# Row maxima of attention scores: a reduction over all keys, or half the keys plus the relu of a difference

## The chip, the core and the metric

The kernel runs on one core of a Trainium2 chip. The core has TensorE (PE, matrix products into PSUM), VectorE (DVE), ScalarE (ACT), GpSimd (POOL) and SyncE (SP, which here only issues DMA transfers). The metric is the device time of one execution in microseconds. Lower is better.

## The reference, cut to what matters

The input has 4 sequences of 1024 tokens and 128 channels. After a layer norm two branches are computed and joined:

```
xn = layernorm(x)                                  # x: (4, 1024, 128)
s  = linear_attention_with_segments(xn)            # 16 heads of 8 channels, segments of 32 tokens
# the other branch, with its softmax attention:
q, k, v = split(layernorm(xn) @ w_qkv + b_qkv)     # 16 heads of 8
scores  = einsum('bqhd,bkhd->bhqk', q, k) / sqrt(8)
attn    = softmax(scores, axis=-1)                 # all 1024 keys, no mask
y = xn + (attn @ v) @ w_o + b_o
y = y + mixture_of_8_experts_top2(layernorm(y))
out = x + s * silu(y)
```

The change concerns the softmax. It needs the maximum over 1024 keys for each query and head. A maximum needs no order: max(a, b) = b + relu(a - b), and q·k1 - q·k2 = q·(k1 - k2).

## The kernel before, in words

The whole kernel is one static order of steps, `PLAN`, which all engines walk through, each doing its own part of a step. The numbers of `SCORES_AT`, `MAXIMA_AT` and the other tables (lines 91 to 122) place each step on a scale on which one **unit** is 8 slots long. A unit is one pair of heads of one sequence: 8 pairs times 4 sequences give 32 units, and 8 more follow that have no scores. `placed()` (line 177) sorts all steps by these numbers. `head()` (line 149) lists what comes before unit 0. Each engine executes its instructions strictly in this order, so an instruction that waits holds up all that stands behind it on its engine.

Within unit u:

- `scores` (line 1281): PE multiplies keys by queries, 128 keys by 512 queries and head at a time, into three PSUM banks. ACT takes the exponential of each (line 818) into `ebuf`: 32 ACTIVATEs of 128x512 per unit. The maximum is subtracted inside the product: three rows of `qs` hold it, as three bf16 parts.
- `weigh` (line 1292): PE multiplies the exponentials by the values, summed over the keys into one PSUM bank. ACT copies it out once per unit (`SUMMED`, line 829), and DVE divides (`SUMS`).
- `MAXIMUM` for the pair of the next unit: 16 steps, one for each of 8 tiles of 128 queries and each of 2 halves of the keys. PE makes 2 products of 128x512, one for each head, into two PSUM banks, and DVE reduces the 128x1024 to two columns of `mx` (line 1091). `SPLIT` (`split_maxima`, line 980) joins the two halves into `mtop` and cuts it into three bf16 parts, `TURN` transposes it, ACT copies it to `mrows` (line 833), and SP writes it into the rows of `qs` (`LOAD_ROWS`, line 568), for which the next unit's first scores wait.
- `LOAD_PAIR` (line 555): SP loads queries and keys of a pair, each value as products of three bf16 parts, from a DRAM scratch into one of `BUFS` = 4 buffers `qs` and `ks`. They get there through `CUT` (POOL, line 735, which cuts 512 columns into bf16 parts in four operations) and `WRITE_PARTS` (SP, line 548).
- `NORMS`, `TURN_X`, `QUERIES`, `KEYS`, `VALUE` prepare half a sequence each, ahead of its turn. From unit 8 on the linear attention of one tile of 128 tokens goes along with each unit (`LINEAR_AT`: `PROJECTED`, `PREFIX0`, `RETRIEVE0` and so on, on all engines). The routing of a sequence's tokens (`ROUTE_AT`) follows its last unit and covers two units (8 and 9, 16 and 17, 24 and 25), and its experts (`EXPERTS_AT`: products with 512 KB of weights for each of 23 slots) cover the following six.

PSUM has 8 banks: three for scores, one for the sum, and a **ring** of four for all else. `allotted()` (line 237) gives each step one or two neighbouring banks in the order of the plan, and PE waits until the last reader of these banks is done. `MAXIMUM` takes two.

```
need(engine, sem, n)     # wait until sem >= n
FREED[stage]             # the semaphore that the reader of a stage's bank raises
READER[stage]            # "D": DVE reads the bank, "A": ACT
```

Of the kernel before, what the change touches and what calls it, by code (L numbers as in the profile page):

```python
# [5 lines left out]
BF16 = mybir.dt.bfloat16  # L6
I32 = mybir.dt.int32
U32 = mybir.dt.uint32
ALU = mybir.AluOpType
# [19 lines left out]
MASKED = -1e30  # L29
SCORE_BANKS = 3  # L30
# [8 lines left out]
BUFS = 4  # L39
# [7 lines left out]
MAXIMA = 2 * TILES  # L47
# [6 lines left out]
(SCORES, WEIGH, SUMMED, SUMS, MAXIMUM, SPLIT, TURN, LOAD_PAIR, LOAD_ROWS, VALUES) = (  # L54
    "scores", "weigh", "summed", "sums", "maximum", "split", "turn", "load_pair", "load_rows", "values")
# [20 lines left out]
READER = {SETUP: "D", MAXIMUM: "D", TURN: "A", SUMS: "D", TURN_X: "D", QUERIES: "D", KEYS: "D", VALUE: "D",  # L76
# [4 lines left out]
DOUBLE = (MAXIMUM, PREFIX0, PREFIX1, RETRIEVE0, RETRIEVE1, TURN_ON, MIX, TURN_Z, TURN_EW, BIAS2)  # L81
FREED = {SETUP: "bank_read", MAXIMUM: "max_read", TURN: "mrows_ready", SUMS: "on_ready", TURN_X: "hT_ready",
# [8 lines left out]
SCORES_AT = ((-0.050, 0.286), (0.424, 0.641), (1.162, 1.688), (2.258, 2.797), (3.206, 4.651), (5.072, 5.180),  # L91
    (5.335, 5.994), (6.117, 6.270))
WEIGH_AT = (0.733, 1.969, 3.308, 3.435, 5.333, 6.043, 6.584, 6.932)
# [3 lines left out]
SUMMED_AT = 7.637  # L97
SUMS_AT = 8.075
LINEAR_AT = ((SCALED, -3.543), (NORMED, -0.462), (PROJECTED, 0.563), (PRODUCTS, 0.996), (MEANS, 2.431), (SEGMENTS,
    3.575), (WEIGHTS, 4.749), (PREFIX0, 4.789), (GATES, 6.144), (PREFIX1, 4.848), (NUMERATOR, 6.584), (STATES,  # L100
    6.148), (RETRIEVE0, 6.767), (RETRIEVE1, 6.861), (RETRIEVED, 7.361), (AVERAGED, 7.106), (DIVIDED, 8.584),
    (OUTPUT, 9.242))

ROUTE_AT = ((SHIFT, 0, -1.555), (TURN_ON, 0, 0.727), (MIX, 0, 1.192), (NORM2, 0, 1.320), (NORM2, 1, 2.052), (NORM2,
    2, 3.727), (NORM2, 3, 5.267), (NORM2, 4, 6.052), (NORM2, 5, 6.394), (NORM2, 6, 6.669), (NORM2, 7, 6.773),
    (TURN_Z, 0, 7.716), (LOGITS, 0, 8.275), (TOP, 0, 9.055), (TOP, 1, 9.548), (RANKS, 0, 10.730), (OWNERS, 0,
    11.978), (SCATTER, 0, 12.087), (SCATTER, 1, 12.567), (SCATTER, 2, 12.946), (SCATTER, 3, 13.235), (PICK, 0,
    13.235), (TURN_EW, 0, 13.773), (BIAS2, 0, 15.630))
EXPERTS_AT = (16.419, 17.237, 17.530, 17.972, 18.548, 18.827, 22.448, 22.548, 22.985, 23.462, 25.639, 26.351,
# [1387 lines left out]
```

## Time and profile before

| | |
|---|---|
| median of 3 runs | 1650.38 us (1645.82 to 1652.8) |
| profiled execution | 1651.64 us, of which span from first to last instruction 1649.9 us |
| PE busy | 1284.8 us, 78% |
| DVE busy | 1205.7 us, 73% |
| ACT busy | 780.6 us, 47% |
| POOL busy | 540.9 us, 33% |
| mean granted TensorE clock | 0.871 |

A "busy" time is the union of an engine's instructions. A row of a group of instructions has its count, busy time and the mean duration of one (neighbouring instructions overlap, so busy time over count is the pitch, a little less than the mean). Behind the second bar it has the time in which the engine stood idle before them, with what ended most of it.

The stretches of the run by the clock of the span: 0 to 103 us setup, the first sequence's preparation and the maxima of unit 0; to 361 us units 0 to 8, of which only the last has linear attention beside it; to 1372 us units 9 to 31 with linear attention, routing and experts; then to 1650 us what the last sequence has left, without scores. A unit ends with the copy of its sum by ACT (line 829): at 128.1 us for unit 0 and at 1371.9 us for unit 31.

### The profile page before, as it was taken

The numbers are of one execution on the slowest core, as the hardware profiler recorded it, in microseconds if no ns is written. First come the engines' busy times: TensorE is split into PE (matmuls) and PEld (weight loads), VectorE is DVE, ScalarE is ACT, GpSimd is POOL, SyncE is SP. The second block draws the span as 40 slices with busy tenths as digits, with TensorE's granted clock in tenths as the row PEclk, the third lists the DMA queues.
The fourth block names the chain that finished last, engine by engine and source line by source line (L and its number), as shares of the span: only waits on it lengthen the run. The fifth ranks groups of instructions, "written<-read, shape, count | busy, mean of one in ns | idle before, by whom it ended". The sixth has DMA issues, their size and how long they took to land.

```text
span 1649.9 us, 24253 instructions
## 1 busy us (share of the span) xinstructions
PE 1284.8 (78%) x7825; PEld 609.3 (37%) x7825; DVE 1205.7 (73%) x2712; ACT 780.6 (47%) x1857; POOL 540.9 (33%) x667
## 2 busy tenths in 40 slices
PE   2268888877998999777989999768999994567760
PEld 1011212233444444333444444233444452446650
DVE  3478898888887877888878877988777745833433
ACT  0036565743555666433656566424666662023320
POOL 5300102115241423526132423536222226553335
PEclk9568899987899999877899999867999998578885
DMA  2300012000323232102242321102222121034321
GB/s 66 102 10 21 13 53 65 20 11 26 94 83 111 57 107 68 50 11 61 74 116 75 96 86 49 45 10 90 85 66 86 60 62 40 23 106 121 96 80 33
DMA packets 131761, 104.32 MB, mean 63 GB/s; under 512 B 12419, under 2 KB 111668, under 8 KB 131636
## 3 DMA queue, kind: packets, MB, share of 16 engines
q1 hardware_dynamic: 127540, 94.37, 19.7%
q0 software_dynamic: 4096, 8.40, 1.7%
q8 instruction: 64, 1.05, 0.3%
q14 instruction: 61, 0.50, 0.1%
HBM read 75.85 MB, written 26.48 MB: 62 GB/s over the span
## 4 chain that ended last, share of the span: by engine, by line
PE 41%; DVE 32%; POOL 6%; issue 6%; DMA 6%; ACT 5%; SPq 4%; POOLq 0%; DVEq 0%; ACTq 0%
PE psum L1271 39%; DVE mx L1091 14%; DMA w_buf<-in_L_ffn_W_dram 3%; ACT ebuf L818 2%; POOL y_rows L718 2%; DMA qs<-mrows 1%; ACT hid L845 1%; SPq L552 1%; DVE prod L968 1%; DVE prodr L968 1%; POOL z_rows L707 1%; DVE den L1155 1%; POOL parts L733 1%; DVE rtmp L919 1%; DMA qk_parts<-parts 1%
## 5 line engine op out<-in xcount | busy, mean ns | idle before, releaser
L1091 DVE TENSOR_REDUCE mx<-psum 128x2 f32<-128x1024 f32 x512 | 611.7, 1220 | 124.1 <-PE psum L1271 117.7
L818 ACT ACTIVATE ebuf<-psum 128x512 f32<-128x512 f32 x1024 | 544.5, 605 | 320.7 <-PE psum L1271 317.6
L1271 PE MATMUL psum<-ks,qs 48*128 48x512 bf16 x1024 | 231.9, 424 | 87.2 <-DVE mx L1091 33.0
L1271 PE MATMUL psum<-ebuf,vbuf 128*32 128x512 f32 x2048 | 298.7, 661 | 0.0
L1271 PE MATMUL psum<-qs,ks 51*128 51x512 bf16 x1024 | 254.0, 413 | 34.3 <-ACT ebuf L818 17.9
L1271 PEld LDWEIGHTS psum<-qs,ks 51*128 51x128 bf16 x1024 | 64.8, 95 | 257.8 <-ACT ebuf L818 165.8
L845 ACT ACTIVATE hid<-psum,b_tile 128x128 f32<-128x128 f32 x368 | 104.9, 368 | 99.7 <-PE psum L1271 99.7
L765 POOL TENSOR_TENSOR tree<-prod 128x512 f32<-128x512 f32 x32 | 40.6, 1268 | 339.5 <-DVE prod L968 339.4
L1271 PE MATMUL psum<-ht,w_buf 128*128 128x128 f32 x736 | 111.6, 299 | 28.3 <-DMA w_buf<-in_L_ffn_W_dram 23.5
L1271 PEld LDWEIGHTS psum<-ks,qs 48*128 48x128 bf16 x1024 | 52.6, 95 | 204.5 <-DVE mx L1091 94.9
L1271 PEld LDWEIGHTS psum<-ht,w_buf 128*128 128x128 f32 x736 | 97.1, 205 | 50.8 <-issue 31.8
L765 POOL TENSOR_TENSOR tree<-prodr 128x512 f32<-128x512 f32 x32 | 40.5, 1265 | 193.8 <-DVE prodr L968 193.8
L1271 PE MATMUL psum<-pv,tri 128*128 128x288 f32 x256 | 90.3, 443 | 16.6 <-POOL pv L760 6.8
L1271 PE MATMUL psum<-w_buf,hid 128*128 128x128 f32 x736 | 94.7, 283 | 0.2
L1271 PEld LDWEIGHTS psum<-w_buf,hid 128*128 128x128 f32 x736 | 88.3, 196 | 9.3 <-issue 5.0
L727 POOL COPY vbuf<-v_all 128x64 f32<-128x64 f32 x64 | 13.2, 239 | 203.3 <-ACT ot L829 203.3
L751 POOL TENSOR_SCALAR qk_min<-qk_exp 128x256 f32<-128x256 f32 x32 | 27.4, 855 | 158.6 <-ACT v_t L863 158.6
L1271 PEld LDWEIGHTS psum<-ebuf,vbuf 128*32 128x32 f32 x2048 | 42.7, 112 | 89.3 <-issue 63.4
L707 POOL DMA_INDIRECT z_rows<-z,row_at x64 | 63.9, 998 | 31.7 <-issue 18.3
L1271 PE MATMUL psum<-state,last_seg 128*128 128x288 f32 x224 | 73.7, 411 | 0.0
L968 DVE TENSOR_TENSOR prodr<-psum,pqk 128x512 f32<-128x512 f32 x64 | 42.3, 688 | 41.9 <-PE psum L1271 41.6
L718 POOL DMA_INDIRECT y_rows<-y_rows_dram,row_at x64 | 61.0, 954 | 28.7 <-issue 28.2
(227 smaller groups left out, 1762.3 us busy)
## 6 DMA issues: line engine op xcount, KB each, us to landing
w_buf<-in_L_ffn_W_dram SPq DMA_DIRECT2D x184, 256.0 KB, 3.0
qk_parts<-parts SPq DMA_DIRECT2D x96, 128.0 KB, 2.4
qs<-qk_parts SPq DMA_DIRECT2D x64, 96.0 KB, 2.3
ks<-qk_parts SPq DMA_DIRECT2D x64, 96.0 KB, 2.3
rows_in<-z_rows SPq DMA_DIRECT2D x44, 128.0 KB, 2.1
y_rows_dram<-rows_out SPq DMA_DIRECT2D x44, 128.0 KB, 1.8
xin<-in_L_attn_x_dram SPq DMA_DIRECT2D x8, 256.0 KB, 2.6
fin<-in_L_attn_x_dram SPq DMA_DIRECT2D x4, 512.0 KB
```

The costliest lines, as they stand in the source:

```text
L552: sp.dma_start(scratch[w, b * H:(b + 1) * H, slot * DK:(slot + 1) * DK, half * HALF:(half + 1) * HALF], parts[:, w, part, :]).then_inc(par ...
L707: pool.indirect_dma_start(out=z_dram[:, :], out_offset=bass.IndirectOffsetOnAxis(ap=row_at[:, b % 2, k, t:t + 1], axis=0), in_=z2[:, t, :] ...
L718: pool.indirect_dma_start(out=y_rows[:, k, t, :], out_offset=None, in_=y_dram[0:SLOTS * P, :], in_offset=bass.IndirectOffsetOnAxis(ap=row_ ...
L733: return pool.tensor_tensor(dst, src, zero_col[:, :].broadcast_to([P, HALF]), ALU.add)
L751: pool.tensor_scalar(qk_min[:, :], qk_exp[:, :], 1.0, None, ALU.min).then_inc(qkmin_ready, 1)
L765: pool.tensor_tensor(tree[:, :, :, :], s4[:, :, 0:4, :], s4[:, :, 4:8, :], ALU.add).then_inc(tree_step, 1)
L818: act.activation(ebuf[:, g % 2, 2 * half + hd, :], score[n % SCORE_BANKS][:, :], ACT.Exp, scale=ATT_SCALE).then_inc(exp_done, 1)
L845: ins = act.activation(hid[i % HID_BUFS][:, c, :], bank[:, c * P:(c + 1) * P], ACT.Relu, bias=b1_tile[:, b % 2, n, c:c + 1])
L919: link(nc.vector.tensor_tensor(c, c, src, ALU.mult))
L968: return nc.vector.tensor_tensor(dst[:, h0 * 64:(h0 + 8) * 64].rearrange("p (h k v) -> p h k v", k=DK, v=DK), bank[:, 0:2 * HALF].rearrang ...
L1091: nc.vector.tensor_reduce(mx[:, j % 2, :, j // 2], bank[:, 0:2 * HALF].rearrange("p (a n) -> p a n", a=2), X_AXIS, ALU.max).then_inc(freed ...
L1271: return pe.matmul(dst, lhsT, rhs, start=first, stop=last, **kw)
```

## The change

- There are 8 tiles of maxima per pair and no longer 16 halves. For each, the new step `DIFFER` makes the products of the queries with k1 - k2 (the difference of the first and second half of the keys; two products of 128x512 into two ring banks), and **ACT** takes their relu into the SBUF tile `diff` (128x1024, one buffer only: it waits for the `MAXIMUM` before it). `MAXIMUM` makes the two products with one half of the keys, and **DVE** adds `diff` and takes the maximum, with one `tensor_tensor_reduce` of 128x512 for each head.
- The key differences: for every second half of a sequence POOL subtracts the halves and cuts the result (`CUT` 2, five operations), SP writes it (`WRITE_PARTS` 2, six transfers), and each `LOAD_PAIR` has two more transfers of 48 rows by 512.
- `BUFS` falls from 4 to 3, and `LOAD_PAIR` waits for one unit later than before. Some setup tiles share memory with others, and the tree of sums on POOL works in place.
- `SPLIT` loses the operation that joined the halves.
- All tables of places in the plan have new numbers.

```diff
-BUFS = 4
+BUFS = 3
-MAXIMA = 2 * TILES
+MAXIMA = TILES
-MAXIMA_AT = (-1.738, -0.206, 0.361, 0.493, 0.716, 1.179, 1.705, 2.292, 2.807, 3.263, 3.375, 3.893, 5.080, 5.097,
-    5.341, 5.909)
-PAIR_AT = ((LOAD_PAIR, 2.539), (VALUES, -0.344), (SPLIT, 5.964), (TURN, 6.468), (LOAD_ROWS, 7.161))
+DIFFER_AT = (-1.108, 0.231, 0.992, 2.089, 2.859, 4.304, 4.983, 5.410)
+MAXIMA_AT = (-0.468, 0.517, 1.137, 2.394, 4.198, 4.532, 5.048, 5.805)
+PAIR_AT = ((LOAD_PAIR, 3.356), (VALUES, -1.294), (SPLIT, 5.946), (TURN, 6.652), (LOAD_ROWS, 6.977))
-LINEAR_AT = ((SCALED, -3.543), (NORMED, -0.462), (PROJECTED, 0.563), (PRODUCTS, 0.996), (MEANS, 2.431), (SEGMENTS,
+LINEAR_AT = ((SCALED, -5.968), (NORMED, -3.995), (PROJECTED, 0.510), (PRODUCTS, 1.651), (MEANS, 0.975), (SEGMENTS,
...
-AHEAD_AT = ((TURN_X, 9.042), (QUERIES, 10.953), (CUT, 10.875), (KEYS, 11.430), (CUT, 10.937), (VALUE, 11.580),
-    (WRITE_PARTS, 9.916), (WRITE_PARTS, 11.873))
+AHEAD_AT = ((TURN_X, 8.890), (QUERIES, 10.006), (CUT, 10.413), (KEYS, 10.737), (CUT, 11.116), (VALUE, 14.539),
+    (WRITE_PARTS, 8.485), (WRITE_PARTS, 11.455), (CUT, 12.284), (WRITE_PARTS, 13.536))
...
             def load_pair(pi):
...
-                need(sp, o_out, pi - 3)
+                sp.wait_ge(parts_out[2], WRITES * (pi // PAIRS + 1))
+                need(sp, o_out, pi - 2)
...
+                for hd in range(2):
+                    sp.dma_start(ks[r][64 * hd:64 * hd + QK_ROWS, T:T + HALF], scratch_d[pi * 2 + hd])\
+                        .then_inc(pair_loaded[r], 16)
...
             def cut(w, hp):
...
+                whole = (qk_f[:, 0, :], qk_f[:, 1 + hp % 2, :], qk_r[:, :])[w]
+                if w == 2:
+                    pool.wait_ge(parts_ready[1], hp + 1)
+                    pool.tensor_tensor(whole, qk_f[:, 2, :], qk_f[:, 1, :], ALU.subtract).then_inc(parts_step, 1)
...
+                elif stage == DIFFER:
+                    bank = job.take(act)
+                    need(act, freed["max_read"], MAXIMA * i + j)
+                    act.activation(diff[:, :, :], bank[:, 0:2 * HALF].rearrange("p (a n) -> p a n", a=2), ACT.Relu)\
+                        .then_inc(freed["diff_read"], 1)
...
-                link(nc.vector.tensor_tensor(mtop[:, :, :], mx[:, 0], mx[:, 1], ALU.max))
...
                 elif stage == MAXIMUM:
                     bank = job.take(dve)
-                    nc.vector.tensor_reduce(mx[:, j % 2, :, j // 2], bank[:, 0:2 * HALF].rearrange("p (a n) -> p a n", a=2), X_AXIS,
-                                            ALU.max).then_inc(freed["max_read"], 1)
+                    dve.wait_ge(freed["diff_read"], MAXIMA * i + j + 1)
+                    for hd in range(2):
+                        ins = nc.vector.tensor_tensor_reduce(diff[:, hd, :], bank[:, hd * HALF:(hd + 1) * HALF],
+                                                             diff[:, hd, :], 1.0, LOWEST, ALU.add, ALU.max,
+                                                             mtop[:, hd, j:j + 1])
+                    ins.then_inc(freed["max_read"], 1)
...
+                elif stage in (DIFFER, MAXIMUM):
+                    r, at = i % BUFS, T if stage == DIFFER else 0
+                    if stage == DIFFER and j == 0:
+                        pe.wait_ge(pair_loaded[r], 96 * (i // BUFS + 1))
                     for hd in range(2):
                         rows = slice(64 * hd, 64 * hd + QK_ROWS)
...
+                        ins = mm(bank[:, hd * HALF:(hd + 1) * HALF], qs[r][rows, j * P:(j + 1) * P],
+                                 ks[r][rows, at:at + HALF])
```

## Rows read from the trace of the kernel before

**Rows 1.** Busy times by stretch of the run (start and end, then length)
```profile
core 0: us, PE busy (x) PEld busy (x) DVE busy (x) ACT busy (x) POOL busy (x), PEclk, DMA share, GB/s
0.00:95.00 95.00, 24.95 (x77) 11.44 (x77) 46.24 (x139) 0.00 (x0) 35.43 (x95) 0.74 0.26 73
128.00:361.00 233.00, 193.18 (x1163) 51.23 (x1159) 200.97 (x408) 142.49 (x284) 29.38 (x40) 0.92 0.11 32
361.00:780.00 419.00, 360.90 (x2186) 167.13 (x2187) 346.89 (x795) 215.44 (x509) 156.77 (x177) 0.88 0.22 64
780.00:1142.00 362.00, 312.54 (x1957) 146.77 (x1956) 300.62 (x664) 195.07 (x466) 131.16 (x149) 0.91 0.24 70
1142.00:1372.00 230.00, 215.84 (x1456) 106.89 (x1454) 159.71 (x303) 151.55 (x375) 58.78 (x74) 0.98 0.26 76
1372.00:1650.00 278.00, 152.00 (x862) 120.63 (x862) 128.31 (x375) 57.98 (x193) 129.38 (x134) 0.75 0.25 71
```

**Rows 2.** Busy times of single units, columns as above: units 3, 7, 11, 15 to 17, 28
```profile
182.00:216.00 34.00, 28.66 (x149) 7.62 (x149) 28.66 (x65) 17.16 (x35) 9.19 (x10) 0.81 0.24 67
297.00:321.00 24.00, 20.61 (x137) 5.17 (x135) 20.75 (x30) 17.01 (x35) 2.73 (x3) 1.00 0.06 18
464.00:511.00 47.00, 41.28 (x261) 20.16 (x258) 35.93 (x79) 25.38 (x63) 17.43 (x20) 0.93 0.36 104
632.00:669.00 37.00, 35.48 (x245) 17.57 (x243) 28.60 (x53) 23.75 (x57) 13.23 (x16) 1.00 0.18 53
669.00:716.00 47.00, 34.82 (x198) 12.81 (x197) 43.04 (x112) 21.80 (x45) 21.30 (x25) 0.85 0.17 49
716.00:780.00 64.00, 48.26 (x233) 21.02 (x234) 55.98 (x135) 21.21 (x47) 32.37 (x32) 0.68 0.09 27
1225.00:1261.00 36.00, 34.26 (x239) 16.88 (x238) 28.34 (x52) 24.13 (x60) 7.71 (x11) 1.00 0.29 86
```

**Rows 3.** The costliest groups of instructions, of the whole run
```profile
L1091 DVE TENSOR_REDUCE mx<-psum 128x2 f32<-128x1024 f32 x512 | 611.7, 1220 | 124.1 <-PE psum L1271 117.7
L818 ACT ACTIVATE ebuf<-psum 128x512 f32<-128x512 f32 x1024 | 544.5, 605 | 320.7 <-PE psum L1271 317.6
L1271 PE MATMUL psum<-ks,qs 48*128 48x512 bf16 x1024 | 231.9, 424 | 87.2 <-DVE mx L1091 33.0
```

**Rows 4.** Groups of instructions on DVE, shapes kept apart
```profile
L968 DVE TENSOR_TENSOR prodr<-psum,pqk 128x512 f32<-128x512 f32 x64 | 42.3, 688 | 41.9 <-PE psum L1271 41.6
L983 DVE TENSOR_TENSOR mtop<-mx 128x16 f32<-128x16 f32 x32 | 9.8, 307 | 1.6
L1217 DVE MATCH_VALUE_LOAD idx<-top,logit 128x8 f32 x32 | 2.4, 74 | 0.0
L1163 DVE TENSOR_TENSOR xout<-psum,xs_all 128x128 f32<-128x128 f32 x32 | 9.1, 284 | 19.6 <-PE psum L1271 19.4
```

**Rows 5.** The scalar_tensor_tensor of line 1257, by its line: its shortest, median and longest
```profile
L1257 DVE SCALAR_TENSOR_TENSOR acc<-y_rows,w_top,acc x64: 340/351/2071, 676.2 to 1628.8; 128x128 f32<-128x128 f32 x64
```

**Rows 6.** Groups of instructions on ACT
```profile
L877 ACT ACTIVATE h2T<-psum 128x1024 f32<-128x1024 f32 x4 | 4.1, 1023 | 2.8 <-PE psum L1450 2.8
L845 ACT ACTIVATE hid<-psum,b_tile 128x128 f32<-128x128 f32 x368 | 104.9, 368 | 99.7 <-PE psum L1271 99.7
L833 ACT ACT_TABLE_LOAD x1 | 1.3, 1283 | 97.8 <-PE psum L1343 97.8
```

**Rows 7.** Instructions in order of time, ACT, in unit 7 (start, length)
```profile
298.46 4.03 ACT L818 ACTIVATE ebuf<-psum 128x512 f32<-128x512 f32 x8 [1.11 <-PE psum L1271]
303.09 2.07 ACT L818 ACTIVATE ebuf<-psum 128x512 f32<-128x512 f32 x4 [0.60 <-PE psum L1271]
```

**Rows 8.** The chain that ended last, in order of time, before unit 0
```profile
64.19 1.16 POOL qk_r L741
...
65.42 1.05 POOL parts L733
...
66.53 1.16 POOL parts L745
67.71 0.52 SPq L552
...
68.91 0.61 SPq L552
...
70.86 2.35 DMA qk_parts<-parts
...
73.64 0.42 SPq L562
...
74.57 2.27 DMA ks<-qk_parts
...
77.63 18.20 DVE mx L1091 x16
```

**Rows 9.** SP's own waits, of the whole run (total, times, longest)
```profile
SPq L552 <- POOL parts L745: 105.7, 10, 15.6
```

More of the change, by code:

```diff
@@ L29 @@
 MASKED = -1e30
+LOWEST = -3e38
 SCORE_BANKS = 3
@@ L46 @@
 UNITS = B * PAIRS
-MAXIMA = 2 * TILES
+MAXIMA = TILES
 SLOTS = 2 * TILES + EXPERTS - 1
 SLOT_PAIRS = (SLOTS + 1) // 2
-(SCORES, WEIGH, SUMMED, SUMS, MAXIMUM, SPLIT, TURN, LOAD_PAIR, LOAD_ROWS, VALUES) = (
-    "scores", "weigh", "summed", "sums", "maximum", "split", "turn", "load_pair", "load_rows", "values")
+(SCORES, WEIGH, SUMMED, SUMS, DIFFER, MAXIMUM, SPLIT, TURN, LOAD_PAIR, LOAD_ROWS, VALUES) = (
+    "scores", "weigh", "summed", "sums", "differ", "maximum", "split", "turn", "load_pair", "load_rows", "values")
 (SCALED, NORMED, PROJECTED, PRODUCTS, MEANS, SEGMENTS, WEIGHTS, GATES, PREFIX0, PREFIX1, STATES, RETRIEVE0, RETRIEVE1,
@@ L73 @@
 SETUP, UNIT = "setup", "unit"
-READER = {SETUP: "D", MAXIMUM: "D", TURN: "A", SUMS: "D", TURN_X: "D", QUERIES: "D", KEYS: "D", VALUE: "D",
+READER = {SETUP: "D", DIFFER: "A", MAXIMUM: "D", TURN: "A", SUMS: "D", TURN_X: "D", QUERIES: "D", KEYS: "D", VALUE: "D",
           NORMED: "A", PROJECTED: "A", MEANS: "D", SEGMENTS: "D", GATES: "A", PREFIX0: "D", PREFIX1: "D", STATES: "D",
@@ L165, in head @@
         yield (WRITE_PARTS, 1, hp)
+        if hp % 2:
+            yield (CUT, 2, hp)
+            yield (WRITE_PARTS, 2, hp)
         yield (UNIT, 0, 0)
@@ L170, in head @@
     for m in range(MAXIMA):
+        yield (DIFFER, 0, m)
         yield (MAXIMUM, 0, m)
@@ L230, in placed @@
                     seen[stage] = w + 1
+                    if w == 2 and half == 0:
+                        continue
                     yield at + step, ((stage, w, hp) if stage in (CUT, WRITE_PARTS) else (stage, hp, 0))
@@ L392, in program @@
         qs = [sb(f"qs{i}", [P, T], BF16) for i in range(BUFS)]
-        ks = [sb(f"ks{i}", [P, T], BF16) for i in range(BUFS)]
+        ks = [sb(f"ks{i}", [P, T + HALF], BF16) for i in range(BUFS)]
         vbuf = [sb(f"vbuf{i}", [P, TILES, 2, 32]) for i in range(2)]
-        mx = sb("mx", [P, 2, 2, TILES])
+        diff = sb("diff", [P, 2, HALF])
         mtop = sb("mtop", [P, 2, TILES])
@@ L544, in _ @@
         def _(sp):
-            PARTS = (Q_PARTS, K_PARTS)
+            PARTS = (Q_PARTS, K_PARTS, K_PARTS)
             WRITES = 16 * len(Q_PARTS)
             def write_parts(w, hp):
-                sp.wait_ge(parts_ready[w], hp + 1)
                 b, half = hp // 2, hp % 2
+                sp.wait_ge(parts_ready[w], hp + 1 if w < 2 else b + 1)
                 for slot, part in enumerate(PARTS[w]):
-                    sp.dma_start(scratch[w, b * H:(b + 1) * H, slot * DK:(slot + 1) * DK, half * HALF:(half + 1) * HALF],
-                                 parts[:, w, part, :]).then_inc(parts_out[w], 16)
+                    rows = slice(slot * DK, (slot + 1) * DK)
+                    to = (scratch[w, b * H:(b + 1) * H, rows, half * HALF:(half + 1) * HALF] if w < 2 else
+                          scratch_d[b * H:(b + 1) * H, rows, :])
+                    sp.dma_start(to, parts[:, w, part, :]).then_inc(parts_out[w], 16)
             def load_pair(pi):
```

99 lines of the change are left out of this document (47 added, 52 removed), and 8 rows, old and new, of the table EXPERTS_AT.

## The prediction, made before the changed kernel ran

> **What bounds the kernel now.** I first cut the run into stretches [rows 1] and then looked at single units [rows 2]; the page's totals hide the differences. In each row, put the busy times of PE, DVE and ACT beside the length of the stretch, and then read the granted clock.
>
> Three kinds of unit appear. With experts beside the scores, PE is the bound: in unit 15 it is busy for 35.48 of 37 us and in unit 28 for 34.26 of 36, at a granted clock of 1.00, that is 2.4 GHz, while DVE has 28 to 29 us [rows 2]. In units with routing, DVE is the bound: 43.04 of 47 us in unit 16 and 55.98 of 64 in unit 17. There PE waits so much that its clock is 0.85 and 0.68 on average, a mixture of the two levels, and its work takes longer for it [rows 2]. In the early units without linear attention nothing is full: in unit 7 PE has 20.61, DVE 20.75 and ACT 17.01 of 24 us, and the three take turns [rows 2]. In the last 278 us there are no scores at all, and before unit 0 the 16 reductions stand alone in the chain for 18.20 us [rows 1, 8].
>
> The changed operation is the largest on DVE: 512 reductions, 611.7 us of busy time, so 1.195 us each [rows 3]. ACT has nothing to do in much of the time: 320.7 us of idle before its exponentials, nearly all of it waiting for PE [rows 3].
>
> **Part 1: DVE.** 16 reductions per pair go, 16 x 1.195 = 19.1 us. 16 `tensor_tensor_reduce` of 128x512 come, one operand from PSUM and one from SBUF. No row shows this operation. Nearest below is the tensor_tensor of the same size with the same kinds of operands, 42.3 / 64 = 0.66 us of pitch [rows 4]. A reducing form may have a second, small instruction for its result; a small one of that sort on DVE takes 0.074 us [rows 4]. So I take 0.73, and 16 x 0.73 = 11.7 us. The upper end comes from the operation with three operands of 128x128: 0.340 us at its shortest against 0.284 for a tensor_tensor that reads PSUM [rows 4, 5]. With an estimated 0.08 us fixed part in it, 128 columns cost 0.26, two nanoseconds each, and 512 of them would take about 1.14 us. `SPLIT` loses one operation, 9.8 / 32 = 0.3 us [rows 4]. Per pair DVE saves 19.1 - 11.7 + 0.3 = 7.7 us, 246 us in all; with the bounds 8.9 down to 1.2 per pair.
>
> The Trainium skill, "Vector Engine (DVE) Microarchitecture Reference", section "Points that are easy to get wrong", says that an operation of this family with two fp32 sources in SBUF runs at half throughput. By that rule the row of the three-operand operation is explained, and the new one would escape, since one source is in PSUM; the trace cannot show the latter.
>
> **Part 2: ACT.** 8 relus of 128x1024 per pair come. The copy of this size from PSUM takes 1.023 us [rows 6]; exponentials have 0.605 as their mean but run at a pitch of 4.03 / 8 = 0.50 [rows 3, 7], so I take off 0.09 and have 0.93, that is 7.5 us per pair and 240 us in all. There is no price for changing functions: 368 relus and 1024 exponentials share one table load in the whole run [rows 3, 6]. In unit 7 ACT goes from 17.0 to 24.5 us in a unit of 24; in unit 15 from 23.8 to 31.3 of 37; in unit 17 from 21.2 to 28.7 of 64 [rows 2].
>
> The Trainium skill, "ScalarE: Activation LUTs", section "Rules for kernel authors", says that relu and max belong on VectorE and not on ScalarE. It speaks against this change, but gives bf16 from SBUF as its case; for fp32 from PSUM this trace has ACT at 1.02 us for 1024 columns [rows 6] and DVE at 1.22 [rows 3], so the measurement takes ACT's side. By the rule the sum would come out with no gain, as in the second rival.
>
> **Part 3: PE.** The 1024 products of queries and keys stay 1024, of the same shape, 231.9 us [rows 3]. Nothing is saved, except by a higher clock.
>
> **Part 4: the new order of waits.** The relu of a tile waits for the `MAXIMUM` of the tile before it (one `diff`), and DVE waits for the relu. Behind the relu on ACT stand the exponentials, and for those PE. Before, the maxima could not hold up an exponential except through PE. A tile costs 0.93 + 1.46 us and two handovers of some 0.05, so 2.5 us; 8 tiles take 20 us, which fits into each unit but fills most of the 24 us of an early one. By the numbers of the plan, four of the seven relus behind a maximum follow it by less than half a slot (0.47, 0.11, 0.45, 0.36), which in unit 7 is under 1.5 us. Such a relu can wait up to 1.4 us. Most of it falls into ACT's idle time where there is any; I charge 0.5 us to each of the ten PE-bound units.
>
> **Part 5: before unit 0.** Here nothing hides anything. The chain runs through POOL's last operation (end 67.7), SP's six issues of 0.6 us and the landing of the last, and the loads with their landing [rows 8]. POOL's five more operations, 1.0 to 1.2 us each, put 5.6 us between, behind which the same six issues and landing follow; the earlier writes are issued meanwhile. Two more load issues per pair add 0.8 us [rows 8]. The first product comes 6.4 us later. The maxima take 8 x 2.5 = 20.3 us instead of 18.2 [rows 8]. Together +8.5 us (bounds 5 and 18, the latter with the slow form of the reduction).
>
> **Part 6: moved steps and transfers.** In the later sequences POOL's 5.6 us and SP's six issues come once per sequence, and POOL is busy for 59 to 157 us of stretches of 230 to 419 [rows 1]: nothing. If POOL were late, its products would wait; bound 6 us in each of three sequences. `WRITE_PARTS` 0 stands 1.5 slots ahead of `QUERIES`, before 1.0, so SP waits some 2 us longer with expert loads and row writes behind it. SP waited so 10 times before, 105.7 us in all [rows 9], off the chain mostly; I take 0, bound 2 us in each of six halves. `LOAD_PAIR` waits for the unit just ended and is issued 3.4 slots after it, more than 3 slots ahead of use: nothing; without this cover a landing of 2.3 us [rows 8]. The linear steps `SCALED` and `NORMED` move ahead by 2.5 to 3.5 slots, `OUTPUT` back by 1.5; I take 0, bounds -10 and +10, which also holds for the last 278 us.
>
> **The sum**, against the profiled execution (1651.6 us; the median of the runs is 1650.4, 0.1% less).
> - Units 1, 2, 4, 6, 7 (27.7, 25.7, 25.0, 24.4 and 24.6 us, 127 in all): ACT at 24.5 to 25 us now leads and needs some room: 26.5 us each, +5.
> - Units 3 and 5 (34.4 and 31.5): DVE goes from 28.7 to 21, and ACT has 24.7; PE's clock of 0.81 rises with fewer pauses [rows 2]. 29 and 28 us: -9. Unit 8 (39.5) loses 4.5.
> - The five routing units 9, 16, 17, 24, 25: DVE leads before and after, 7.7 us less each: -38.5.
> - Seven units like 11 (41.28 of 47 us, clock 0.93 [rows 2]), where PE leads with DVE close behind: 2 us each for fewer pauses: -14.
> - Eleven units like 15 and 28: PE was full: 0, and +5 for part 4.
> - Before unit 0: +8.5. Last stretch: 0.
>
> Sum: 5 - 9 - 4.5 - 38.5 - 14 + 5 + 8.5 = -47.5. 1651.6 - 47.5 = 1604 for a profiled execution, **1603 us** as the median. So of 246 us taken from DVE a fifth is seen. Chance 0.47.
>
> **Rivals.**
> 1. *PE gets its clock back.* At full clock PE's work in the 362 us of units 18 to 25 is about 0.91 x 312.5 = 284 us [rows 1]. If each such eight units came to 330 us, gaining 31 in each eight instead of 18, and the early units to 24.5, the sum is near 1552. For it: clocks of 0.68 and 0.85 in the very units that DVE frees [rows 2]. Against: the routing is a chain of small linked DVE steps that stays. Chance 0.14.
> 2. *ACT becomes the bound next to PE.* With 31 of 37 us on ACT and 35.5 on PE, in strict order, the full units lose 1.7 us more (17 of them) and the early ones 1.5 (5): +37, so 1640. For it: no unit ran above 96% of its leading engine before. Against: ACT's idle time [rows 3]. Chance 0.15.
> 3. *Slower: exponentials held up by DVE.* The mechanism is that of part 4: a relu waits in front of exponentials for a DVE busy with linear attention or routing. 256 relus at 0.35 us on the path are +90: about 1693. It decides from 0.19 us per relu (48 / 256). For it: the four close places in the plan, and DVE's three-operand steps of up to 2.07 us [rows 5]. Against: PE waits for exponentials only through three banks, and ACT has slack. Chance 0.17.
> 4. *The reduction runs at the slow rate* (1.14 us): DVE saves 1.2 us per pair, ACT still gains 7.5, a tile takes 3.4 us. Then routing units give 6 instead of 38.5 us, the start costs 8 more, units 3, 5 and 8 and the seven mixed ones give nothing, and the early units lose 1.5 more: near 1680. Chance 0.07.
>
> **Range.** From 1548, to take in rival 1, to 1675, with bounds of parts 5 and 6 and rival 2; rival 3 and the upper part of rival 4 are outside, with about 0.2. About 0.5% can be told from no change, so faster is below 1642: the forecast, rival 1 and over half of rival 2, 0.69. Within 0.5%: 0.11. Slower: rivals 3 and 4 less what ends near 1650, 0.20.
>
> **What the profile after would show.** DVE busy near 960 us (of it 374 in the new operation, 0.73 us each in pitch) and ACT near 1020; 256 relus of 1.02 us. Routing units shorter by 7 to 8 us with a higher clock; units like 15 and 28 unchanged within 1 us; early units at 26 to 27 us with ACT over 90% busy; the first exponential 8 us later. Wrong would be: ACT waiting for DVE before its relus for more than 50 us in all; PE waiting longer for exponentials than before; full units that change by several us, which would mean that PE wasn't their bound; or a different length of the last stretch, which only the new order can cause.

## The result, and the profile after

The changed kernel takes 1642.9 us (median of 10 runs, 1636.1 to 1648.2) against 1651.3 for the kernel before: ratio 0.9944, 95% interval 0.9921 to 0.9967. It is faster by about 8 us; 1603 was forecast. The profiled execution is a quick one of its kind, 1636.4 us with a span of 1634.6, so the comparison of the two traces shows 15.3 us, 7 more than the medians. Times of the experiments were taken in four sittings, in which the kernel before had medians from 1645.7 to 1651.2 us; so each run is given with its ratio to the kernel before in its own sitting, and a difference between runs of different sittings is good to some 5 us.

The page of the changed kernel: busy time of each engine with its share of the span, and the costliest groups.

```profile
PE 1301.1 (80%) x7825; PEld 610.3 (37%) x7825; DVE 905.6 (55%) x3192; ACT 1014.4 (62%) x2113; POOL 565.2 (35%) x684
...
L833 ACT ACTIVATE ebuf<-psum 128x512 f32<-128x512 f32 x1024 | 550.4, 609 | 159.8 <-PE psum L1298 158.4
L1116 DVE CUSTOM_DVE_ANT_0 diff<-psum,diff 128x512 f32<-128x512 f32 x512 | 333.2, 688 | 356.9 <-PE psum L1298 238.5
L848 ACT ACTIVATE diff<-psum 128x1024 f32<-128x1024 f32 x256 | 264.0, 1031 | 99.7 <-PE psum L1298 73.7
L1298 PE MATMUL psum<-ks,qs 48*128 48x512 bf16 x1024 | 225.0, 419 | 98.5 <-DMA ks<-kd_parts 22.7
```

The new operations cost what the rows of before had suggested: 688 ns for the combined reduction, as the tensor_tensor of its size [rows 4], and 1031 ns for the relu, as the copy of its size [rows 6]. DVE's busy time fell by 300 us, not by the 246 that were forecast: with the second instruction running beside the next reduction, the 512 new ones keep DVE busy for 335.3 us, 0.655 each and not 0.73. ACT's rose by 234. A quarter less work on the engine that was at 73% gave half a percent of time. ACT's idle time ahead of its exponentials halved from 320.7 [rows 3] to 159.8 us.

Busy times of single units of the changed kernel, with the columns of [rows 1]: units 3, 7, 11, 15, 16, 17 and 28, the answers to [rows 2].

```profile
196.80:228.10 31.30, 26.20 (x149) 6.93 (x149) 18.59 (x70) 25.04 (x44) 9.17 (x10) 0.89 0.28 76
316.80:344.30 27.50, 22.53 (x135) 5.39 (x135) 12.33 (x45) 24.85 (x44) 2.73 (x3) 0.94 0.07 19
475.80:518.20 42.40, 40.26 (x267) 19.83 (x265) 27.55 (x95) 33.23 (x71) 17.85 (x20) 1.00 0.43 118
645.00:688.80 43.80, 36.26 (x222) 15.60 (x222) 22.43 (x73) 29.98 (x63) 18.99 (x21) 0.92 0.19 53
688.80:735.80 47.00, 39.72 (x207) 14.16 (x209) 39.03 (x130) 28.87 (x54) 16.89 (x20) 0.79 0.12 34
735.80:788.10 52.30, 42.93 (x225) 19.38 (x223) 40.48 (x137) 28.24 (x53) 32.58 (x31) 0.76 0.12 41
1217.40:1256.30 38.90, 36.16 (x241) 16.92 (x237) 19.43 (x69) 31.56 (x69) 9.02 (x12) 1.00 0.28 81
```

Read the third number (DVE) and the fourth (ACT) against the length. In unit 7 ACT is busy for 24.85 of 27.5 us, where it had 17.01 of 24 [rows 2]. Unit 17 has lost 11 us; DVE needs 40 there and no longer 56. The new operation and the lost one of `SPLIT` save 8.9 us in a unit (276.4 + 9.8 over 32 units), so the rest are steps of DVE that moved or ran quicker. Unit 28 was full of PE's work at full clock before and is 2.6 us longer now.

All units, put together by the kinds of the prediction. Each number is a sum of differences between the starts of the copies that end the units, in us; the runs e2 to e12 are those of the next section. The kinds are listed by unit number; "mixed" are those like unit 11, "full" those like units 15 and 28.

| | before | after | e2 new places only | e3 DVE short | e11 ACT load | e12 both loads | e4 relus short | e5 two buffers |
|---|---|---|---|---|---|---|---|---|
| to the end of unit 0 | 128.1 | 142.8 | 128.5 | 119.4 | 128.6 | 121.3 | 134.2 | 137.0 |
| early units 1, 2, 4, 6, 7 | 127.3 | 138.7 | 141.4 | 128.6 | 145.0 | 143.5 | 128.9 | 141.4 |
| units 3, 5, 8 | 105.4 | 105.9 | 106.1 | 100.3 | 105.8 | 102.1 | 107.0 | 100.9 |
| routing 9, 16, 17, 24, 25 | 279.1 | 237.4 | 263.6 | 250.3 | 277.5 | 252.7 | 234.3 | 228.3 |
| mixed 10, 11, 13, 18, 19, 21, 26 | 317.3 | 311.1 | 324.3 | 305.1 | 322.7 | 315.4 | 315.1 | 310.6 |
| full 12, 14, 15, 20, 22, 23, 27 to 31 | 414.6 | 433.2 | 437.9 | 402.6 | 428.2 | 422.4 | 424.1 | 431.7 |
| last stretch | 278.0 | 265.4 | 267.0 | 281.4 | 278.7 | 278.5 | 266.9 | 267.6 |
| span | 1649.9 | 1634.6 | 1668.9 | 1587.7 | 1686.5 | 1635.9 | 1610.5 | 1617.5 |

Each column is one execution, and not every row of it is equally firm. The plans of the runs e6 and e14 below are those of the kernel before up to the end of units 30 and 25. Yet the same early units took 127.3, 134.3 and 126.6 us in the three traces, and the same routing units 279.1, 273.7 and 281.5; in the slower of the early ones PE's granted clock was lower, 0.89 against 0.96 from 196.8 to 321 us. So differences below 8 us in these two rows say little. Units 3, 5 and 8 agreed within 2 us (105.4, 103.8, 103.5), the full units up to 30 within 1 us in two traces (381.2, 380.1), and the start (128.1, 126.8, 128.2) too.

### The profile page after: what moved, and what is told of

The parts are those of the page before. It is cut to its first block, busy times and chain, and to the rows that moved or that the text cites. A ratio compares the mean times of both kernels' runs of the same rounds, so it can differ in the third digit from the quotient of the medians.

```text
span 1634.6 us, 25608 instructions
## 1 busy us (share of the span) xinstructions
PE 1301.1 (80%) x7825; PEld 610.3 (37%) x7825; DVE 905.6 (55%) x3192; ACT 1014.4 (62%) x2113; POOL 565.2 (35%) x684
## 4 chain that ended last, share of the span: by engine, by line
PE 47%; DVE 13%; ACT 12%; POOL 9%; issue 8%; DMA 6%; SPq 5%; POOLq 0%; DVEq 0%; ACTq 0%
PE psum L1298 44%; ACT ebuf L833 5%; DVE diff L1116 5%; ACT diff L848 4%; POOL z_rows L717 3%; DMA w_buf<-in_L_ffn_W_dram 3%; SPq L560 2%; POOL y_rows L728 2%; DMA qs<-mrows 2%; ACT hid L865 1%; POOL parts L743 1%; PE psum L1387 1%; SPq L579 1%; DVE z L1221 1%; DMA qk_parts<-parts 1%
## 5 line engine op out<-in xcount | busy, mean ns | idle before, releaser
L833 ACT ACTIVATE ebuf<-psum 128x512 f32<-128x512 f32 x1024 | 550.4, 609 | 159.8 <-PE psum L1298 158.4
L1116 DVE CUSTOM_DVE_ANT_0 diff<-psum,diff 128x512 f32<-128x512 f32 x512 | 333.2, 688 | 356.9 <-PE psum L1298 238.5
L848 ACT ACTIVATE diff<-psum 128x1024 f32<-128x1024 f32 x256 | 264.0, 1031 | 99.7 <-PE psum L1298 73.7
L1298 PE MATMUL psum<-ks,qs 48*128 48x512 bf16 x1024 | 225.0, 419 | 98.5 <-DMA ks<-kd_parts 22.7
L781 POOL TENSOR_TENSOR prod<-prod 128x512 f32<-128x512 f32 x32 | 40.8, 1274 | 347.8 <-DVE prod L988 347.7
L1298 PE MATMUL psum<-ht,w_buf 128*128 128x128 f32 x736 | 113.3, 301 | 33.6 <-DMA w_buf<-in_L_ffn_W_dram 24.9
L717 POOL DMA_INDIRECT z_rows<-z,row_at x64 | 66.0, 1031 | 27.8 <-issue 18.3
L988 DVE TENSOR_TENSOR prod<-psum,pqk 128x512 f32<-128x512 f32 x64 | 43.7, 683 | 57.5 <-PE psum L1298 57.5
```

The source lines that it names most:

```text
L717: pool.indirect_dma_start(out=z_dram[:, :], out_offset=bass.IndirectOffsetOnAxis(ap=row_at[:, b % 2, k, t:t + 1], axis=0), in_=z2[:, t, :] ...
L781: pool.tensor_tensor(s4[:, :, 0:4, :], s4[:, :, 0:4, :], s4[:, :, 4:8, :], ALU.add).then_inc(tree_step, 1)
L833: act.activation(ebuf[:, g % 2, 2 * half + hd, :], score[n % SCORE_BANKS][:, :], ACT.Exp, scale=ATT_SCALE).then_inc(exp_done, 1)
L848: act.activation(diff[:, :, :], bank[:, 0:2 * HALF].rearrange("p (a n) -> p a n", a=2), ACT.Relu)\
L988: return nc.vector.tensor_tensor(dst[:, h0 * 64:(h0 + 8) * 64].rearrange("p (h k v) -> p h k v", k=DK, v=DK), bank[:, 0:2 * HALF].rearrang ...
L1116: ins = nc.vector.tensor_tensor_reduce(diff[:, hd, :], bank[:, hd * HALF:(hd + 1) * HALF], diff[:, hd, :], 1.0, LOWEST, ALU.add, ALU.max, ...
```

## The experiments

My theory after the comparison was: between unit 0 and unit 31 the mechanism pays nothing, because ACT is nearly as full as PE now, and the gain is that of moved steps. The rivals were that the added waits between ACT and DVE take the gain back, and that DVE's time had never been worth much.

**The places alone.** Both halves of the change were run without each other: e1 is the new mechanism with the old tables of places, e2 the old mechanism with the new tables.

```diff
 e1 (changed kernel)
-DIFFER_AT = (-1.108, 0.231, ...)
-MAXIMA_AT = (-0.468, 0.517, ...)
+DIFFER_AT = (-1.738, 0.361, ...)    # every second old place of a half
+MAXIMA_AT = (-0.206, 0.493, ...)    # and those between
 (all other tables: those of the kernel before)
 e2 (kernel before)
-MAXIMA_AT = (-1.738, -0.206, ...)
+MAXIMA_AT = (-1.108, -0.468, 0.231, 0.517, ...)
 (all other tables: those of the changed kernel)
```

> The changed kernel with the tables of places of the kernel before; the differences and maxima take the old places of the 16 halves in turn, and the added cut and write keep their new ones. Theory (the new mechanism pays nothing between units 0 and 31 because ACT is nearly as full as PE; what the changed kernel gains, 12.5 us, comes from the last stretch, whose steps were only moved): 1655 to 1675 us, with a last stretch near 278 us. Rival (the mechanism itself pays, the places add little): 1635 to 1650 us.

> The kernel before, with its 16 reductions and four pair buffers, but with the new tables; the reductions stand at the 16 places of the differences and maxima. Theory (the moved steps give the gain): 1630 to 1645 us, with a last stretch near 265 us. Rival (the new places suit only the new engine loads): 1655 us or more, even if the last stretch is short.

e1 took 1728.9 us (ratio 1.048, 1.045 to 1.050), e2 1677.9 (1.019, 1.016 to 1.021). Neither theory held. e1 lies above both of its ranges, and e2 came out as its rival had it: the new places suit only the new loads. Each is slower than both kernels: places and mechanism belong together. The new mechanism in the old order loses 78 us, and the new places in the old kernel make full and early units longer by 37 us while routing units and last stretch gain 26. So no part of the result can be put down to "the mechanism" or "the moves" by simple subtraction.

**What DVE's time is worth, and what ACT's.** e3 takes time from DVE and changes nothing else; e4 takes the relus' time out of the changed kernel.

```diff
 e3 (kernel before; maxima over part of the keys)
-bank[:, 0:2 * HALF].rearrange("p (a n) -> p a n", a=2), X_AXIS, ALU.max
+bank[:, 0:2 * HALF].rearrange("p (a n) -> p a n", a=2)[:, :, 0:288], X_AXIS, ALU.max
 e4 (changed kernel)
-act.activation(diff[:, :, :], bank[...], ACT.Relu)
+act.activation(diff[:, 0, 0:64]..., bank[...][:, :, 0:32], ACT.Relu)
-tensor_tensor_reduce(diff[:, hd, :], bank[...], diff[:, hd, :], ...)
+tensor_tensor_reduce(bank[...], bank[...], diff[:, 0, :], ...)
 (the rest of diff is set to zero once)
```

> The kernel before, its reductions cut to 2x288 of 2x512 columns, so the maxima are taken over part of the keys. This takes about 7.4 us per pair from DVE, as the change does, and adds nothing to ACT and no wait. My price of DVE's time in the prediction: routing units 7 to 8 us shorter each, 1590 to 1605 us in all. Rival (PE's order and clock bound the run, DVE's time is hardly worth anything): 1630 us or more.

> The changed kernel with relus of 2x32 columns in place of 2x512 (0.7 us less on ACT each, 180 us in all); the reductions read fixed zeros for the rest, so the maxima cover mainly half of the keys, and write back to their PSUM bank. Theory (ACT's added work takes the gain back): 1585 to 1605 us, the early units back to 24 or 25 us. Rival (the waits between ACT and DVE or the order take it back, whatever the relu's length): 1630 us or more.

e3: 1588.3 us (0.9615, 0.958 to 0.965). DVE's busy time falls by 223 us, and the run by 62, just above my price (46 to 61 us). It comes in other places than I had thought: the routing units give 29 us, 4.4 to 7.0 each; the full units give 12, so they weren't held by PE alone; the early ones give nothing. e4: 1598.7 us (0.968, 0.966 to 0.971), 44 less than the changed kernel for 186 us less on ACT, and the early units are back at 128.9. The edit isn't quite clean: the reductions write to PSUM there and take 714 ns in place of 688, so DVE is busy for 21 us more. So DVE's relief is worth about what I had thought, and something on ACT's side eats it.

**Waits or load?** e7 and e8 shorten the combined reductions, alone and with the relus; e5 gives the relu two buffers, in bf16 so that both fit, and it need not wait for the maximum before.

```diff
 e7, e8 (changed kernel; maxima over part of the keys)
-tensor_tensor_reduce(diff[:, hd, :], bank[:, hd * HALF:(hd + 1) * HALF], diff[:, hd, :], ...)
+tensor_tensor_reduce(diff[:, hd, 0:32], bank[:, hd * HALF:hd * HALF + 32], diff[:, hd, 0:32], ...)
 e8 also
-act.activation(diff[:, :, :], bank[...], ACT.Relu)
+act.activation(diff[:, :, 0:32], bank[...][:, :, 0:32], ACT.Relu)
 e5 (changed kernel)
-diff = sb("diff", [P, 2, HALF])
+diff = sb("diff", [P, 2, 2, HALF], BF16)
-need(act, freed["max_read"], MAXIMA * i + j)
+need(act, freed["max_read"], MAXIMA * i + j - 1)
 (relu and reductions use diff[:, j % 2])
```

> The changed kernel, DVE's combined reductions cut to 32 of 512 columns each (0.5 us less each, 256 us in all); the maxima cover part of the keys. Theory (ACT and PE are the bounds, DVE is at 55%): 1625 to 1640 us, of it 7 us before unit 0. Rival (DVE's chain of relu and maximum still binds): 1600 us or less.

> The changed kernel with both the relus (2x32 columns) and the reductions (32 columns) cut: PE's work and the order alone are left. Theory: 1575 to 1590 us, little under the run with short relus alone (1599), since what is left is PE and the order. Rival (ACT and DVE each hold PE up by themselves): 1560 us or less.

> The changed kernel with two buffers for the relu's result (in bf16, so that both fit; same instructions and places). The relu of a tile no longer waits for the maximum just before it. Theory (ACT's busy time is what costs): within 8 us of the changed kernel's 1643, since ACT waited for DVE only 24.6 us in all before its relus; before unit 0 the tiles can overlap, 8 x (2.57 - 1.4) = up to 9 us less. Rival 3 of the prediction (exponentials held up behind a relu that waits for DVE): 1615 us or less.

e7: 1588.2 us (0.964). With DVE at 55% busy I expected little, and 55 us went (51 by the ratios) for 246 us of DVE's time: the theory's second half, that ACT and PE are the bounds and DVE isn't, fell. e8: 1543.7 us (0.936), as the rival of that run had it: 99 us below the changed kernel, about the sum of 44 and 55. e5: 1619.3 us (0.982, 0.979 to 0.985), between the theory (within 8 us of 1643) and the rival (1615 or less), nearer to the rival. The second buffer is worth 24 us, or 20 by the ratios. The two traces differ by 17.1: 5.8 before the end of unit 0, 5.0 in units 3, 5 and 8, 9.1 in routing units, but only 1.5 in the full ones. The relus and reductions last as long in bf16 (1037 and 688 ns), so it isn't their length. That the trace of the changed kernel lists so little of this wait (the last line below: total, times and longest) was what misled me:

```profile
DVE diff L1116 <- ACT diff L848: 115.8, 87, 24.9
...
ACT diff L848 <- DVE mtop L1116: 24.6, 26, 1.6
```

In e5 the relus' wait for DVE is gone from the list, and DVE's wait for the relu is 91.3 us in place of 115.8 (24.8 and 24.9 of these are the one wait before the first reduction). The sum of the two lines falls by 49 us for 24 us of run.

**The load without the chain.** The decisive pair: e11 is the kernel before with 8 relus per pair that nobody waits for (POOL's sums work in place to make room), e12 has the short reductions of e3 as well. So e12 carries both shifted loads, in the old order, without the change's waits, its start or its places.

```diff
 e11, e12 (kernel before; e12 with the edit of e3)
+                if stage == MAXIMUM and j % 2:
+                    n = TILES * i + j // 2
+                    need(act, dump_step, n)
+                    act.activation(dump[...], ident[:, :].unsqueeze(1).broadcast_to([P, TILES, P]), ACT.Relu)\
+                        .then_inc(dump_step, 1)
 ...
 (POOL: tree and tree2 go, the sums are written over their source)
```

> The kernel before plus 8 relus of 128x1024 per pair on ACT, from a constant in SBUF into a tile that nobody reads, each at every second maximum; ACT waits for nothing new and nobody waits for them (the sums on POOL work in place to make room). Theory (ACT has slack in the old order, the load alone costs little): 1655 to 1670 us. Rival (ACT's load costs what it costs in the changed kernel, 44 us, in any order): 1690 us or more.

> Both engine loads of the change without its chain: the kernel before with reductions of 2x288 columns and the 8 unread relus of 128x1024 per pair. Theory: the gain of the short reductions (62 us) stays for the most part, 1595 to 1615 us, and so the rest of what the change lacks (1643) is its chain of relu and maximum, its start and its places. Rival (ACT's load takes the gain back by itself): 1630 us or more.

e11: 1688.4 us (1.025, 1.021 to 1.029): 41 us for 225 us of work on an engine that was busy 47% of the time, in the old order, and with no new wait. The theory is out by 18 us or more, and the rival's bound of 1690 is missed by under 2: it is near the price of e4. POOL's change shows in no busy time (542.1 us against 540.9). e12: 1640.6 us (0.9955, 0.9933 to 0.9978), against 0.9944 for the change itself. The shift of load alone, DVE to ACT, already uses up the gain. It takes more than the two runs would give singly: -62 and +41 make -21, and e12 is 7 us below the kernel before by its ratio. On top of e3 the same relus cost 52 us (56 by the ratios): with DVE relieved, ACT's time is dearer. e12 still has 80 us more on DVE than the changed kernel (985.6 against 905.6), so that the two agree in sum and not in each part, as the table shows.

How ACT's load reaches PE is seen in e11, ACT's instructions in order of time, in an early unit (start, length):

```profile
302.28 1.08 ACT L826 ACTIVATE dump<-ident 128x1024 bf16<-128x1024 f32 x1
303.22 2.08 ACT L817 ACTIVATE ebuf<-psum 128x512 f32<-128x512 f32 x4
305.13 1.11 ACT L826 ACTIVATE dump<-ident 128x1024 bf16<-128x1024 f32 x1
306.08 3.09 ACT L817 ACTIVATE ebuf<-psum 128x512 f32<-128x512 f32 x6
```

ACT has no pause here, where it had one of 0.60 us before four exponentials and one of 1.11 before eight [rows 7]. A relu that stands in front of exponentials delays them by up to its length, if they are ready by then, and PE's next scores wait for a score bank. Four lines of waits, for the kernel before, e3, e11 and e12, in this order:

```profile
PEld psum L1271 <- ACT ebuf L818: 189.8, 306, 1.9
```
```profile
PEld psum L1271 <- ACT ebuf L818: 207.1, 353, 1.7
```
```profile
PEld psum L1275 <- ACT ebuf L817: 227.8, 398, 2.1
```
```profile
PEld psum L1275 <- ACT ebuf L817: 232.1, 437, 2.1
```

PE's weight loads wait 38 us longer for exponentials in e11 than in the kernel before, 30 of these in the five early units. In e12 they wait 25 us longer than in e3, for a loss of 52. These sums don't add up to the losses: in e11 the same weight loads wait 34 us less for DVE's maxima (130.5 in place of 164.9), which come free meanwhile. That the load costs 41 us is shown by the run; that it does so through the wait for exponentials is shown for the early units, and elsewhere only in part.

**Two attempts at the order.** e9 is e5 with the difference of the next tile ahead of this tile's maximum. e10 is the changed kernel with the old places for all but scores, maxima and pair steps.

```diff
 e9 (run e5; the same 16 places, two by two exchanged)
     for m in range(MAXIMA):
-        yield (DIFFER, 0, m)
+        if m == 0:
+            yield (DIFFER, 0, 0)
+        if m + 1 < MAXIMA:
+            yield (DIFFER, 0, m + 1)
         yield (MAXIMUM, 0, m)
 e10: LINEAR_AT, ROUTE_AT, EXPERTS_AT, FINAL_AT, NORMS_AT, AHEAD_AT of the kernel before
```

> The changed kernel with two buffers for the relu's result (as in the run e5, 1619 us) and the difference of the next tile placed ahead of the maximum of this one, in the same 16 places. By the time a maximum's bank is filled its relu is done, so DVE reads it at once and ring banks come free earlier. Theory (what is left of the loss is banks that wait for the chain difference, relu, maximum): 1590 to 1610 us, and 8 us less before unit 0. Rival (ACT's and DVE's busy times as such are what costs): 1612 us or more.

> The changed kernel; scores, weighing, differences, maxima and pair steps keep the new places, all other steps (linear attention, routing, experts, final steps, preparation of the next sequence) have the old ones. Theory (the full units lost 8 us or more by these moved steps, the last stretch gained 12): within 10 us of the changed kernel's 1643, full units shorter and last stretch 278. Rival (the new places as a whole belong together): 1660 us or more.

e9: 1667.6 us (1.013), 48 slower than e5, against my theory. e10: 1794.4 us (1.086), the slowest of all. An order that looks better for one chain, or that was good for another kernel, costs more than the whole change is worth. Why e9 loses is open. The theory's own part came true: DVE's wait for relus is gone from the list. In its place relus wait for DVE, as the relu of tile m + 1 now stands right behind the maximum of tile m - 1, whose buffer it needs (total, times, longest):

```profile
ACT diff L851 <- DVE mtop L1119: 51.3, 62, 2.5
```

e5 has no such wait, and DVE waits 305.7 us for PE before its reductions, e5 248.4. It may also be that the next difference keeps two ring banks full while the maximum takes the other two, so that the ring has none for the steps between; that wasn't tested.

**The last stretch and the start.** e6 is the kernel before with the new places for the last sequence's linear steps, routing, experts and end; e14 adds the experts and final steps of the sequence before it; e13 is e5 with unit 0's maxima by halves, so that the first loads don't wait for key differences.

```diff
 e6, e14 (kernel before; _T: tables of the changed kernel)
-        for stage, step in LINEAR_AT:
+        for stage, step in (LINEAR_AT if v < UNITS - PAIRS else LINEAR_AT_T):
 (the same for ROUTE_AT, EXPERTS_AT and FINAL_AT with b < B - 1; e14: the last two with b < B - 2)
 e13 (run e5)
         if hp % 2:
+            yield (LOAD_PAIR, 0, 0)
             yield (CUT, 2, hp)
             yield (WRITE_PARTS, 2, hp)
 ...
 (pair 0: no loads of differences, and 16 tensor_reduce in place of relus and combined reductions)
```

> The kernel before, in which only the linear steps of the last sequence, its routing, its experts and the final steps take the changed kernel's places (in the stretch after unit 31; the tables of the earlier sequences stay). Theory (the last stretch gains by its places alone): the last stretch 278 -> 266 us, 1638 to 1642 us in all, the same as the changed kernel. Rival (it needs the new state at the end of unit 31): above 1646 us.

> The run e6 (kernel before, last sequence's steps at the new places, 1652 us) in which the experts of the sequence before the last, and its final steps, take the new places too. Theory (the last stretch is 12 us shorter in the changed kernel because these come to their end earlier): last stretch 266 to 270 us. Rival (it needs the new order of scores and maxima too): 277 us or more.

> The run e5 (changed kernel, two buffers for the relu's result, 1619 us) with the maxima of unit 0's pair made as before, by 16 reductions, so that its loads wait for no key differences. Theory (the start costs what the trace shows: 6.4 us of cutting and writing, and the chain of relus): end of unit 0 from 137.0 to about 128 us, 1608 to 1613 us in all. Rival (the start's delay is hidden by waits later): 1616 us or more.

e6: 1651.6 us (1.002, 0.9995 to 1.004), with a last stretch of 279.0 us. The last sequence's own places do nothing. e14: 1655.6 us (1.004, 1.002 to 1.007), with a last stretch of 270.6 us but 4.0 more in unit 31 and 10.6 more in the full units as a whole. So 7 of the 12.6 us of the shorter last stretch are the earlier sequence's experts done sooner, and they take their time from the units before. In the changed kernel, too, part of the 12.6 us may come back as length of full units; how much isn't settled. e13: 1617.9 us (0.983, 0.978 to 0.988), the end of unit 0 at 131.3 us in place of e5's 137.0. The 5.7 us are seen there, but the whole run can't be told from e5's 1619.3, so the expectation of 1608 to 1613 wasn't met; the rival's bound of 1616 was.

e5, at 0.982, and e13 are faster than both kernels of the case.

## Why the prediction was wrong

The direction was right and the time lies within the range, but the gain is 8 us and not 48. By the terms of the sum, with the spans of the two traces:

| term | forecast | measured |
|---|---|---|
| routing units | -38.5 | -41.7 |
| first exponential | +8.5 | +9.0 |
| unit 0 after it | not in the sum | +5.7 |
| early units | +5 | +11.4 |
| units 3, 5, 8 | -13.5 | +0.5 |
| mixed units | -14 | -6.2 |
| full units | +5 | +18.6 |
| last stretch | 0 | -12.6 |
| sum | -47.5 | -15.3 |

*Right.* The prices of the single operations held nearly. For the combined reduction 0.73 us was assumed. It has a second instruction of 83 ns, the read of the accumulator, but this runs beside the next one: on the chain of the first unit the two reductions of a tile take 0.69 and 0.60 us. What DVE's time is worth was right in sum: -38.5, -13.5 and -14 make -66 us for 246 us of DVE, and e3 measured -62 for 223.

*Right in part by luck: the routing units.* The total of -41.7 is near -38.5, but no unit did what was forecast, 7.7 us less each: units 9, 16, 17, 24 and 25 changed by -14.0, 0, -11.3, -4.3 and -12.2 us. In e3, where only DVE's time was cut, they gave 29 us together, and the new places alone gave 15 in e2, which the prediction had at nothing. (These are single executions; see the note under the table.)

*Right: the start,* step by step. The chain that ended last, before unit 0 of the changed kernel (start, length):

```profile
72.87 1.16 POOL parts L761
74.05 0.52 SPq L560
...
77.19 2.40 DMA kd_parts<-parts
...
81.90 1.92 DMA ks<-kd_parts
...
88.53 1.03 ACT diff L848
...
89.69 0.69 DVE diff L1116
90.39 0.60 DVE diff L1116
...
91.10 1.03 ACT diff L848
```

A tile takes 91.10 - 88.53 = 2.57 us, for which 2.5 had been worked out, and the first exponential starts at 112.03 us and not at 103.01. What I left out is that unit 0 itself can get longer: 25.1 us became 30.8. Only part of that is the relus between its exponentials, as unit 0 takes 26.9 us in e11, which has as many. In the changed kernel PE is busy for 28.3 of the 30.8 us at a granted clock of 0.67; before it was 0.77 (from 103 to 128 us). Which step costs the clock is open; with short relus (e4) unit 0 takes 26.3 us.

*Wrong: part 2 and its entry in the sum, ACT's load taken at nothing where ACT didn't lead.* This is the step that failed: +5 us was forecast for it, and it costs 41. I took ACT's 320.7 us of idle before exponentials [rows 3] for room, and charged a loss only in the five early units, where ACT would pass the unit's length. The mixed units and units 3, 5 and 8 were even given a gain by an estimate of "fewer pauses" for PE. But that idle time wasn't free: an exponential is on the way from PE to PE, and what stands in front of it delays PE. e11 shows it with no wait for another engine added: +41 us; of the 36.6 between the traces 17.7 are in early units (where 8 may be chance), 13.6 in full ones, about 1.2 in each, and 5.4 in mixed ones. e4 shows the other side: 186 us less on ACT in the changed kernel give 44 us back. This is rival 2 (ACT becomes the bound next to PE, 1640 us), with chance 0.15. Its size of +37 fits e11's in sum; its shares of 29 in full and 7.5 in early units don't. The gains by "fewer pauses" weren't the error: e3 has 12.2 us in the mixed units for the 14 forecast, though only 5.1 for the 13.5 in units 3, 5 and 8. ACT's load took them back: e12 has -1.9 and -3.3. That the time still lies within the range is owed to its width of 127 us.

*Wrong: part 4, 5 us for the added waits.* e5 shows 20 to 24 us for the single buffer alone. The 5 us stood for the full units, where e5 gives back 1.5; the rest came at the start, in units 3, 5 and 8 and in the routing units, where nothing was charged. The working also misread the places: five of the seven relus behind a maximum follow it by less than half a slot (0.475, 0.465, 0.106, 0.451, 0.362), not four. Waits of the kind of rival 3 were at work, at 24 / 256 = 0.09 us per relu, half of the 0.19 from which it would have decided; e5 doesn't show whether the time was lost by exponentials behind a waiting relu, as rival 3 has it, or by DVE's wait for the relu. I had named as a sign that ACT would wait for DVE before its relus for over 50 us in all; it waited 24.6, so that sign was badly chosen. The other end of the same chain, DVE waiting 115.8 us for relus, was larger, and it fell by 24.5 us in e5.

*Wrong: part 6, the moved steps taken at zero.* They were worth -12.6 us in the last stretch and, in e2, +37 in early and full units. All new places together cost the old kernel 27 us in e2, against bounds of 10 either way, and the table of e2 shows that even the sign depends on the stretch. Unit 15, forecast unchanged within 1 us, is 6.1 longer in the changed kernel, 7.8 in e2 and 0.8 in e11: that is the places. Of the steps on PE, DVE and ACT the prediction had looked at three linear ones only, while routing, experts and scores moved too.

*The signs.* Two of the four that were to show an error came: full units changed by several us (unit 15), and the last stretch changed. ACT's wait for DVE and PE's wait for exponentials stayed below their marks. For exponentials PE's weight loads wait even less than before, 141.6 us against 189.8; only with the wait for relus, which hold ring banks as well, is ACT's part larger, 203.8 us:

```profile
PEld psum L1298 <- ACT ebuf L833: 141.6, 262, 1.7
...
PEld psum L1298 <- ACT diff L848: 62.2, 97, 2.8
```

*Rival 1* (1552 us by PE's clock) didn't come: the mean granted clock went from 0.871 to 0.878. *Rival 4*: the operation runs at the full rate. With one source in PSUM it takes 688 ns for 512 columns. The rule of the Trainium skill that the prediction quoted from "Vector Engine (DVE) Microarchitecture Reference", section "Points that are easy to get wrong", halves the throughput only for two sources in SBUF, and the trace is in line with it; no run here has this operation with both sources in SBUF. The rule of the Trainium skill from "ScalarE: Activation LUTs", section "Rules for kernel authors", that relu and max belong on VectorE, came nearer to the result, though not by its reason: the relu on ACT is quicker than the reduction on DVE (1031 ns against 1220 for 1024 columns from PSUM), but ACT's time was dear. The prediction put that rule's outcome at no gain and at rival 2 in one sentence; rival 2, at 1640 us, is a gain of 11.

## What to carry to other kernels

An engine's idle share says nothing of what its time costs. Here one more microsecond on ACT, idle for half of the run, cost 0.18 us of run (e11), and one less on DVE, at 73%, gave 0.28 (e3): load moved between two engines of one loop keeps the difference at best. Here it kept less, as the relief of DVE made ACT's time dearer: 0.24 us for each microsecond on top of e3. Before such a move, put the load where it would go, as work that nobody waits for, together with the relief it buys, and look at the time. And where the order is written out by hand, compare mechanisms only with an order of their own for each; here the wrong one cost 78 us (e1), nine times the result.

## What the runs showed of the hardware

The combined reduction of DVE with one source in PSUM and one in SBUF takes as long as the plain tensor_tensor (688 ns against 683 to 689 for 512 columns), so the reduction adds nothing to it. Its second instruction, from the groups of the changed kernel on DVE:

```profile
L1116 DVE DVE_READ_ACCUMULATOR2_ANT mtop<- 128x1 f32 x512 | 42.5, 83 | 0.0
```

For 32 columns in e7 the operation takes 190 ns, so 480 columns cost 498 ns, 1.04 ns each. With the bf16 result and bf16 second source of e5 it stays at 688 ns. When its result goes to PSUM, as in e4, it takes 714 ns, and the read of the accumulator 141.
